# A graph layer on one core: neighbour sums of h before the weights, with one level of Strassen's method

**Trace summary.** How to read it: one execution, slowest core, us unless ns; L and a number is a source line. 1 busy time by engine, 2 the same in 40 slices (tenths; PEclk the granted TensorE clock), 3 DMA queues, 4 the chain that set the end, 5 groups by cost and what they waited for, 6 DMA issues and landing times.

```text
span 305.9 us, 4489 instructions
## 1 busy us (share of the span) xinstructions
PE 296.8 (97%) x1296; PEld 140.2 (46%) x1296; DVE 209.0 (68%) x522; ACT 167.9 (55%) x229; POOL 30.1 (10%) x43
## 2 busy tenths in 40 slices
PE   8897999999999999999999999999999999999993
PEld 7643444444444444444444444444444444444441
DVE  3475787873686677677777666777777666777774
ACT  1376677777355566666655556666655555663000
POOL 0334344444200000000000000000000000000000
PEclk9999999999999999999999999999999999999999
DMA  6788889633198879878887988797987885001010
GB/s 190 253 272 312 312 330 420 264 137 137 29 319 321 310 269 423 292 301 308 330 307 287 394 320 321 261 418 277 291 343 320 312 282 235 0 0 69 17 34 17
DMA packets 13334, 76.76 MB, mean 251 GB/s; under 512 B 1552, under 2 KB 3216, under 8 KB 5136
## 3 DMA queue, kind: packets, MB, share of 16 engines
q1 hardware_dynamic: 11744, 72.49, 64.4%
q10 hardware_dynamic: 1584, 4.20, 3.4%
HBM read 72.48 MB, written 4.19 MB: 251 GB/s over the span
## 4 chain that ended last, share of the span: by engine, by line
PE 93%; DVE 3%; DMA 1%; issue 1%; ACT 1%; DVEq 0%; ACTq 0%
PE acc L579 70%; PE ps_zs L522 18%; PE ps_ht L516 2%; DMA x_sb<-x 1%; DVE h_space L467 1%; PE ps_zs L504 1%; DVE mask L393 1%; PE acc L541 1%; DVE moments L347 0%; PE acc L532 0%; DVE z L388 0%; ACT s_sb L263 0%; ACT h_space L252 0%; DVE w_fold L479 0%; DVE w_fold L482 0%
## 5 line engine op out<-in xcount | busy, mean ns | idle before, releaser
L579 PE MATMUL acc<-z,mask 128*128 128x512 f16 x1024 | 222.1, 379 | 0.0
L579 PEld LDWEIGHTS acc<-z,mask 128*128 128x128 f16 x1024 | 97.8, 98 | 117.5 <-issue 0.6
L322 ACT ACTIVATE mask<-raw,steep_bias 128x2048 f16<-128x2048 int32 x56 | 109.1, 1999 | 0.0
L316 ACT COPY w_fold<-acc 128x256 f32<-128x256 f32 x32 | 11.9, 373 | 102.2 <-PE acc L579 102.2
L522 PE MATMUL ps_zs<-w_fold,h_space 128*128 128x512 f32 x128 | 60.7, 598 | 2.0 <-DVE z L388 2.0
L467 DVE TENSOR_TENSOR h_space<-h_space 128x1024 f16<-128x1024 f16 (+2 forms) x96 | 45.1, 470 | 3.3
L467 DVE TENSOR_TENSOR h_space<-mask 128x2048 f16<-128x2048 f16 x32 | 39.0, 1220 | 0.6
L244 POOL TENSOR_TENSOR s_sb<-s_sb,bias 128x256 f32 x32 | 27.0, 845 | 42.6 <-ACT s_sb L263 42.6
L472 DVE TENSOR_SCALAR deg<-ps_ht 128x1 f32<-128x1 f32 x32 | 5.1, 158 | 37.7 <-PE ps_ht L584 37.7
L522 PEld LDWEIGHTS ps_zs<-w_fold,h_space 128*128 128x128 f32 x128 | 21.9, 190 | 19.0 <-issue 15.5
L262 ACT CAST z<-ps_zs 128x256 f32 (+1 forms) x32 | 11.9, 372 | 21.7 <-PE ps_zs L522 21.6
(11 more groups left out here) (45 smaller groups left out, 83.1 us busy)
## 6 DMA issues: line engine op xcount, KB each, us to landing
raw<-adj_t SPq DMA_DIRECT2D x64, 1024.0 KB, 6.0
x_sb<-x SPq DMA_DIRECT2D x8, 512.0 KB, 4.5
out<-x_sb ACTq DMA_DIRECT2D x7, 512.0 KB, 7.7
mask<-w_comb SPq DMA_DIRECT2D x2, 256.0 KB, 5.6
out<-x_sb ACTq DMA_DIRECT2D x4, 128.0 KB, 1.7
mask<-w_nb_t SPq DMA_DIRECT2D x1, 256.0 KB, 4.1
mask<-w_self_t SPq DMA_DIRECT2D x1, 256.0 KB, 5.3
mask<-b_comb SPq DMA_DIRECT2D x1, 128.0 KB, 5.9
```

Source lines behind the costliest of these rows:

```text
L322: nc.scalar.activation(mask_halves[:, slot, :], raw[:, slot, :], ACT.Sigmoid, bias=steep_bias[:], scale=2 * STEEP).then_inc(converted, 1)
L579: last = nc.tensor.matmul(acc[b][:, :], mask[:, k, j * P:(j + 1) * P], z[:, j, :], start=(j == 0), stop=(j == T - 1))
```

**Starting point.**

- time, median of 3 runs: 309.67 us (308.13 to 309.94)
- span of the profiled execution, first to last instruction: 305.9 us
- TensorE matmul (PE), busy: 296.8 us, 97% of the span
- VectorE (DVE), busy: 209.0 us, 68%
- ScalarE (ACT), busy: 167.9 us, 55%
- mean transfer rate: 251 GB/s; 318 GB/s from 150 to 220 us
- chain that ended last: PE 93%, DVE 3%, the rest 4%
- smallest stores of the output, 128 KB: issue to landing: 1.7 us

**Task.**

```python
h = relu(layernorm(x))                      # x: 4096 x 256, float32
mask = (adj > 0)                            # adj: 4096 x 4096, int32
deg = sum(mask, axis=1)
agg = mask @ h / max(deg, 1)
self_f = h @ W_self + b_self                # W_self, W_nb: 256 x 256
nb_f = agg @ W_nb + b_nb
out = concat(self_f, nb_f) @ W_comb + b_comb    # W_comb: 512 x 256
result = x + relu(out)
```

**Change tried.** The order of the products is turned round: first mask times h, then the folded weights. Everything is held transposed, so that the mask is the moving operand (512 columns of output nodes) and 128 x 128 blocks of h, as high and low float16 parts, are stationary. The output is cut into four blocks of nodes; in each block, the product of a 2 x 2 arrangement of mask quarters and h quarters is done with seven products in place of eight, over eight groups of k, which makes 32 units. A unit is 7 products of 4 matmuls. VectorE makes the sums that the seven products need, of the mask for every unit (`a_side`) and of h for the first eight (`b_side`, `take_low`). h is transposed for the self part by `dma_start_transpose`, issued from ScalarE, four for each group; the self part is 16 float16 matmuls for a group, run in units 1 to 8. The folded neighbour weights act on the combined sums of a block in float32, 8 matmuls a block, in the block after it and, for the last block, at the end. The normalising arithmetic moves to GpSimd. The degree's reciprocals go through DRAM to be spread over the partitions. The raw adjacency has four buffers of 1 MB in place of eight, the mask three units. All loops are unrolled.

```diff
+PAIRS = 16
+GROUPS = 8
+BLOCKS = 4
+UNITS = BLOCKS * GROUPS
+COLS = 512
+RAWS = 4
+RING = 3
+
+A11, A12, A21, A22, S1, S4, S2, S3 = range(8)
+T1, T2, T3, T4, B21, B22, B11, B12 = range(8)
+P1, P6, P7, P5, P2, P4, P3 = range(7)
+PRODUCTS = ((P1, A11, B11), (P6, S2, T2), (P7, S3, T3), (P5, S1, T1), (P2, A12, B21), (P4, A22, T4), (P3, S4, B22))
+BOTTOM_FIRST = ((1, 0), (1, 1), (0, 0), (0, 1))
...
+            for b in range(BLOCKS):
+                pool.wait_ge(rdeg_ready, b + 1)
+                pool.dma_start(rd_dram[b].rearrange("e (p c) -> p e c", p=P),
+                               rdeg[:, :].rearrange("p (e c) -> p e c", e=2)).then_inc(rd_stored, 16)
+                if b == 0:
+                    pool.wait_ge(self_done, GROUPS - 1)
+                pool.wait_ge(rd_stored, 16 * (b + 1))
+                pool.dma_start(rdeg_wide, rd_dram[b:b + 1].rearrange("b e n -> b (e n)").broadcast_to([P, 2 * COLS])
+                               .rearrange("p (e n) -> p e n", e=2)).then_inc(rd_landed, 16)
+                for k, (side, half) in enumerate(BOTTOM_FIRST):
+                    pool.wait_ge(out_ready, 4 * b + k + 1)
+                    pool.dma_start(out[b][:, half, side, :], x_out[:, half, side, :]).then_inc(stored, 16)
...
+            def normalise(g):
+                act.wait_ge(shift_ready, g + 1)
+                if g >= 2:
+                    act.wait_ge(low_ready, g - 1)
+                for s in range(2):
+                    for side in range(2):
+                        k = 2 * s + side
+                        o = B21 if side else B11
+                        last = nc.scalar.activation(
+                            parts[:, g % 2, o:o + 2, s, :],
+                            xs[:, g, k * D:(k + 1) * D].rearrange("p (h n) -> p h n", h=2), ACT.Relu,
+                            bias=shift[:, g, k:k + 1], scale=rstd[:, g, k:k + 1])
+                last.then_inc(h_ready, 1)
+
+            def take_high(g):
+                act.wait_ge(t_ready, g + 1)
+                if g >= 2:
+                    act.wait_ge(ht_landed[g % 2], 64 * (g // 2))
+                nc.scalar.copy(ops[:, :, 2 * g:2 * g + 2, 0, :], parts[:, g % 2, 0:7, :, :])
+                nc.scalar.copy(ops_b12[:, g % 2, :, 0, :], parts[:, g % 2, B12, :, :]).then_inc(high_ready, 1)
+
+            def transpose_h(g):
+                act.wait_ge(low_ready, g + 1)
+                if g >= 2:
+                    act.wait_ge(self_done, g - 1)
+                for half, side, o in ((0, 0, B11), (1, 0, B12), (0, 1, B21), (1, 1, B22)):
+                    source = ops_b12[:, g % 2] if o == B12 else ops[:, o, 2 * g:2 * g + 2, :, :]
+                    act.dma_start_transpose(h_t[:, g % 2, half, side].rearrange("p s q n -> p (s q) n"),
+                                            source.rearrange("p s q n -> p (s q n)")).then_inc(ht_landed[g % 2], 16)
+
+            def convert(step):
+                u, s = step // 2, step % 2
+                act.wait_ge(raw_landed[step % RAWS], 16 * (step // RAWS + 1))
+                if u >= RING:
+                    act.wait_ge(unit_done, u - RING + 1)
+                if u == RING - 1:
+                    act.wait_ge(ws_ready, 1)
+                    act.wait_ge(cols_ready, 2)
+                nc.scalar.activation(mask[:, u % RING, A11:A22 + 1, s * COLS:(s + 1) * COLS],
+                                     raw[:, step % RAWS, :].rearrange("p (q n) -> p q n", q=4), ACT.Sigmoid,
+                                     bias=steep_bias[:], scale=2 * STEEP).then_inc(converted, 1)
+
+            def take_self(g, half):
+                act.wait_ge(self_done, g + 1) if half else act.wait_ge(self_half_done, g + 1)
+                nc.scalar.activation(xs[:, g, half * COLS:(half + 1) * COLS], misc[:, :], ACT.Identity,
+                                     bias=bias[:, half:half + 1], scale=unscale_cols[:, half:half + 1]
+                                     ).then_inc(s_ready, 1)
...
+            for u in range(GROUPS):
+                convert(2 * u)
+                if u >= 2:
+                    take_self(u - 2, 0)
+                convert(2 * u + 1)
+                if u >= 2:
+                    take_self(u - 2, 1)
+                if u + 1 < GROUPS:
+                    take_high(u + 1)
+                transpose_h(u)
+                if u + 2 < GROUPS:
+                    normalise(u + 2)
...
+            def b_side(g):
+                f = parts[:, g % 2]
+                dve.wait_ge(h_ready, g + 1)
+                nc.vector.tensor_tensor(f[:, T1], f[:, B12], f[:, B11], ALU.subtract).then_inc(t1_ready, 1)
+                nc.vector.tensor_tensor(f[:, T3], f[:, B22], f[:, B12], ALU.subtract)
+                dve.wait_ge(t1_ready, g + 1)
+                nc.vector.tensor_tensor(f[:, T2], f[:, B22], f[:, T1], ALU.subtract).then_inc(t2_ready, 1)
+                dve.wait_ge(t2_ready, g + 1)
+                nc.vector.tensor_tensor(f[:, T4], f[:, B21], f[:, T2], ALU.subtract).then_inc(t_ready, 1)
+
+            def take_low(g):
+                dve.wait_ge(high_ready, g + 1)
+                t = slice(2 * g, 2 * g + 2)
+                nc.vector.tensor_tensor(ops[:, :, t, 1, :], parts[:, g % 2, 0:7, :, :], ops[:, :, t, 0, :], ALU.subtract)
+                nc.vector.tensor_tensor(ops_b12[:, g % 2, :, 1, :], parts[:, g % 2, B12, :, :],
+                                        ops_b12[:, g % 2, :, 0, :], ALU.subtract).then_inc(low_ready, 1)
+
+            def a_side(u):
+                m = mask[:, u % RING]
+                dve.wait_ge(converted, 2 * u + 2)
+                nc.vector.tensor_tensor(m[:, S1], m[:, A21], m[:, A22], ALU.add).then_inc(s1_ready, 1)
+                nc.vector.tensor_tensor(m[:, S3], m[:, A11], m[:, A21], ALU.subtract).then_inc(s3_ready, 1)
+                dve.wait_ge(s1_ready, u + 1)
+                nc.vector.tensor_tensor(m[:, S2], m[:, S1], m[:, A11], ALU.subtract).then_inc(s2_ready, 1)
+                dve.wait_ge(s2_ready, u + 1)
+                nc.vector.tensor_tensor(m[:, S4], m[:, A12], m[:, S2], ALU.subtract).then_inc(s4_ready, 1)
+                first_of_block = u % GROUPS == 0
+                target = counts if first_of_block else counts_pair
+                if first_of_block and u > 0:
+                    dve.wait_ge(deg_summed, u // GROUPS)
+                dve.wait_ge(s4_ready, u + 1)
+                nc.vector.tensor_tensor(target[:, :, :], m[:, S1:S4 + 1, 0:COLS], m[:, S1:S4 + 1, COLS:2 * COLS],
+                                        ALU.add).then_inc(pair_counted, 1)
+                dve.wait_ge(pair_counted, u + 1)
+                if not first_of_block:
+                    nc.vector.tensor_tensor(counts[:, :, :], counts[:, :, :], counts_pair[:, :, :],
+                                            ALU.add).then_inc(counted, 1)
...
+            def scale(b):
+                dve.wait_ge(rd_landed, 16 * (b + 1))
+                dve.wait_ge(c22_ready, b + 1)
+                nc.vector.tensor_tensor(comb_4, comb_4, rdeg_wide[:, 1, :], ALU.mult).then_inc(scaled_ready, 1)
...
+            for u in range(GROUPS):
+                if u + 1 < GROUPS:
+                    b_side(u + 1)
+                a_side(u)
...
+            def product(u, i):
+                p, slot, o = PRODUCTS[i]
+                b, g = u // GROUPS, u % GROUPS
+                for s in range(2):
+                    t = 2 * g + s
+                    for part in range(2):
+                        last = nc.tensor.matmul(bank[p][:, :], ops[:, o, t, part, :],
+                                                mask[:, u % RING, slot, s * COLS:(s + 1) * COLS],
+                                                start=(g == 0 and s == 0 and part == 0),
+                                                stop=(g == GROUPS - 1 and s == 1 and part == 1))
...
+            def self_half(g, half):
+                for c in range(KC):
+                    for part in range(2):
+                        for w_part in range(2):
+                            last = nc.tensor.matmul(
+                                misc[:, :], ws_split[:, w_part, c, half * P:(half + 1) * P],
+                                h_t[:, g % 2, c, :, :, part, :].rearrange("p e s n -> p (e s) n"),
+                                start=(c == 0 and part == 0 and w_part == 0),
+                                stop=(c == KC - 1 and part == 1 and w_part == 1))
...
+            def neighbours(b, k):
+                side, half = BOTTOM_FIRST[k]
+                for c in range(KC):
+                    last = nc.tensor.matmul(nb_bank(b, k)[:, :], wn[:, c, half * P:(half + 1) * P], chunks[side][c],
+                                            start=(c == 0), stop=(c == KC - 1))
+                last.then_inc(nb_done, 1)
...
+            for u in range(UNITS):
+                b, g = u // GROUPS, u % GROUPS
+
+                def begin(i, taken):
+                    if b > 0 and g == 0:
+                        pe.wait_ge(taken, b)
```

(172 more changed lines are left out.)

586 lines of the change are left out of this document (244 added, 342 removed).

**Predicted.** TensorE was taken to bound the kernel before. From 309.7 us, 38 less TensorE work, plus 11 (head), 15 (first block) and 9 (end) gave 307; block starts and gaps made it 315 us, range 296 to 336.

**Outcome.** Slower: a run takes 10.5% more time than it did.

The changed kernel takes 340.9 us (median of four runs, 339.6 to 353.1) where the kernel before takes 308.9 us (305.9 to 309.9). The ratio is 1.105, 95% interval 1.097 to 1.113: 32 us slower. The ratio leaves one disturbed run of 353.1 us out. The span of the profiled execution is 339.5 us.

What follows compares the result with a forecast made beforehand.

Steps and rivals of the forecast that it cites:

- a head of 25 us: Before the first product: normalising, sums of h, split and first mask conversion in series on ScalarE and VectorE; 11 us lost.
- a first block of 92 (eight units of 11.5): First block: ScalarE needs about 11.5 us a unit against 9.6 of TensorE work; some 15 us lost over eight units.
- three later blocks of 57: Blocks after the first: should stay near TensorE's pace, 57 us each, if transfers hold 330 GB/s.
- an end of 19: After the last product: reciprocals through DRAM twice, scaling, 8 float32 matmuls, finish and store; about 19 us, 13 lost against 4.
- 8 us for the starts of blocks and for gaps: Allowance lifting 307 to 315 us: 2 us at each block's start, some clock or transfer loss in gaps.
- no less than SyncE's 0.42 us each: First block: lower bound for issuing each of a unit's four transposes from ScalarE, counted in its 11.5 us.
- slow transposes as the way to 330 us or more: Slower case: if transposes are slow to issue, the kernel takes 330 us or more; no separate chance given.
- 11.5 us against 9.6: One first-block unit: ScalarE's summed work and transpose issues against TensorE's 44 matmuls at 217 ns.
- 6 us for the 16 float32 instructions: The end: 8 float32 matmuls, two instructions each, take 6 of the 19 us, already counted in TensorE's busy time.
- the forecast had 258: Whole kernel: TensorE's busy time after the change, setup and degrees included, put at 258 us.
- The 38 us less of TensorE work: Whole kernel: TensorE's busy time falls by 38 us, most of it expected to come back as waiting.

**Why the prediction fell short.**

- **The direction was the likelier one, the size was not.** Slower had been given 0.52, with a likeliest time of 315 us and a range up to 336; measured were 340.9 us. The main cause: ScalarE, held by the issue of transposes and by GpSimd's late arithmetic, made TensorE wait in the first eight units. That block took 104.0 us, where its 336 matmuls of 217 ns make 73. With the transposes issued from SyncE and GpSimd's arithmetic given a lead, the time fell from 340.9 to 321.4 us; with two more orders changed, VectorE's mask sums before its scaling and the degrees earlier, both in the later blocks, to 307.6 us, at the same number of matmuls.
- **Term by term.** The forecast's sum has a head of 25 us, a first block of 92 (eight units of 11.5), three later blocks of 57, an end of 19, and 8 us for the starts of blocks and for gaps. The span had 24.6, 104.0, 186.2 (for 171) and 24.7 us. The forecast counted the self parts of all eight groups in the first block; the eighth, 3.5 us, runs in the second.
- **What held: the head.** The first product had been put at about 25 us; it ran at 24.6, against 14.1 for the first product before. GpSimd's arithmetic, which the forecast did not name, held ScalarE there for 1.1 us only (from 9.9 to 11.0 us); before that ScalarE waited for the folded weights.
- **The first step that failed: the transposes at "no less than SyncE's 0.42 us each".** The sum for ScalarE's 11.5 us a unit used that bound as the price. An issue of a transpose took 1.3 us of ScalarE's queue in the median (1.2 to 5.1), four of them 5.2 to 5.7 us in most units, of which ScalarE then stood still for some 3. The forecast named slow transposes as the way to 330 us or more and gave them no chance of their own. Moving them to SyncE alone gave 8 us (332.8 us); plain copies in their place, which leave the transposition out, gave the same (331.8 us, one run).
- **The step that was missing: GpSimd.** The normalising arithmetic had been moved there, and the sum had no term for it. Its chain of 18 small operations took 5.5 us at the start and about 10 us beside VectorE's passes (20.5 to 31.2 us, 45.6 to 55.7). In the first and third unit it ended within 0.7 us of the issue of the transposes, so that ScalarE would have stood for either. A lead for GpSimd alone gave nothing (341.5 us), because the transposes held ScalarE in the same place; both together gave 19 us, where one by one they gave 8 and 0. Adding up busy times per engine, 11.5 us against 9.6, cannot show this: a unit took 13.0 us on average, and no engine was busy for more than 83.5 of the 104 us.
- **The later blocks "near TensorE's pace, 57 us each, if transfers hold".** The transfers held 336 GB/s in the second block, and ScalarE waited for the adjacency for 0.2 us in the whole span, so that the four buffers in place of eight hardly held it up. But the three blocks took 60.5, 63.8 and 61.9 us. The first of them holds one group's self part (3.5 us). In the other two the reciprocals' way through DRAM stopped VectorE before the mask sums of unit 2, and so TensorE for 5.6 and 3.9 us. With the mask sums put first, the stops shrank to 0 and 1.1 us and the time to 334.4 us. The sum had only a lump of 8 us for all such things.
- **The end was 24.7 us, not 19.** TensorE waited 7.4 us for the reciprocals, and its granted clock over the end was 0.70. The forecast had 6 us for the 16 float32 instructions there; at its own 474 ns they make 7.6, and they were busy 10.0.
- **The lower clock gave nothing back in the head.** TensorE's products took 233 ns for 217, about 14 us of busy time, and its matmuls for the self part 267 ns, 6 us more; its busy time was 280.8 us, where the forecast had 258. With idle matmuls before the first product and before the last float32 ones, which kept the clock at 0.97 for 0.62 from 20 to 30 us, the kernel took 346.6 us: no faster. Inside the first block the clock was not tested. There it was part of the loop between the engines: after a wait of 4.9 us for ScalarE, eight matmuls of the self part took 3.6 us for 1.9, and ScalarE waited 1.8 us for them.
- **The 38 us less of TensorE work were no gain by themselves.** With eight products in place of seven, which need no sums of h and half the mask sums, the changed kernel took 339.0 us: the 28 us that Strassen's step saves and what its sums cost came out even. In the first block TensorE was not the limit, and in the later ones the seven stop 9.5 us for mask sums, the eight nowhere. In the kernel with all the orders changed eight products took 320.5 us and seven 307.6. Even there less than half of the 28 us arrives. In the later blocks the seven gain 12.0 us of 21, in the first 1.4 of 7, and at the end they lose 2.1. The mask sums that the seven need hold TensorE back (5.7 us of waits that the eight have not); the granted clock, 0.948 for 0.975, may be part of the rest, which is not shown.

**What to carry to other kernels.**

When a change takes work off the engine that is busy 97% of the time, cost the chain of the other engines through one unit, with every issue, order and wait in it, and not their busy times. Two waits in one place hide each other: an experiment that removes one and shows little has not cleared it; remove both. An issue of a transfer is work of the engine that issues it, so put costly ones on a queue that has nothing to compute, and put work that others need ahead of a wait in an engine's own order.

**What the runs showed of the hardware.**

- The issue of a DMA transpose of 128 x 512 float16 from SBUF to SBUF took 1.3 us of the issuing queue in the median (1.2 to 5.1) from ScalarE and the same (1.2 to 2.3) from SyncE; a plain copy of the same data 0.6 us (0.5 to 1.2).
- A GpSimd operation of 128 x 4 float32 took 0.2 us alone (the power 1.05) and 0.65 or 1.98 us beside a VectorE operation of two tensors, of 0.69 or 2.02 us; beside the moments, which read one tensor, it stayed at 0.2 us. The Trainium skill, SBUF — State Buffer, section "Who interferes with whom", says that "A DVE instruction with two SBUF inputs contends with a GpSimd instruction that reads SBUF". The trace agrees, in each of these pairs. The changed kernel with eight products has fewer such passes: its chain for the third group runs beside none of them and takes 5.5 us (28.3 to 33.8), where it took 10.7 in the changed kernel.
- TensorE's granted clock was 0.62 over 20 to 30 us, a mean of its two levels of 1.2 and 2.4 GHz, after 8.5 us without matmuls; with that gap filled it was 0.97.
